# A token's two expert outputs ordered by expert number, and the first half of them read back ahead of the second

### What is the reference?

```python
x = x + _L0_gnn_ref(_layernorm(x, axis=-1), adj, L0_gnn_W, L0_gnn_a)      # x: (32, 256, 128)
x = x + _L0_ffn_ref(_layernorm(x, axis=-1), Wg, bg, W1, b1, W2, b2)
# _L0_ffn_ref
gate_logits = xf @ Wg + bg                     # (8192, 8)
top_w, top_i = jax.lax.top_k(gate_logits, 2)
top_w = jax.nn.softmax(top_w, axis=-1)
w_dense = jnp.sum(jax.nn.one_hot(top_i, E) * top_w[..., None], axis=1)
out = jnp.zeros_like(xf)
for e in range(8):
    h = jax.nn.gelu(xf @ W1[e] + b1[e], approximate=False)     # H = 512
    out = out + w_dense[:, e:e + 1] * (h @ W2[e] + b2[e])
```

### What was edited?

When a token is routed, VectorE also notes whether its best expert has a higher number than its second best (`swapped`, from f = 8 - expert number). The tags of such a token's two rows are exchanged, so the first half of `expert_out` now holds the output of the lower-numbered expert, which is one of 0 to 6, and the weights are exchanged to match (`w_slot`). From the running sum of tiles an expert, VectorE computes how many tiles of each of the eight `y_sb` slots belong to experts 0 to 6 (`early_landed`). SyncE waits for that many to land, reads the first half in 4 chunks of 1 MB, then waits for all scatters and reads the second half in 16 chunks, each to its own place. VectorE adds the whole first half after its last output tile and then the second half, and chunks are stored as they are finished. The three `Fori` loops of the last stage are unrolled.

```diff
-        y_row = sb("y_row", [P, 2, TT], U32)
+        y_row = sb("y_row", [P, 2, TT])
...
-        yf = wf[:, :].rearrange("p (s c t d) -> p s c t d", s=YS, c=2, t=FT)
+        y_low = wf[:, :].rearrange("p (t d) -> p t d", d=D)
+        y_high = [w[:, :].bitcast(F32).rearrange("p (t d) -> p t d", d=D) for w in (w1h, w1l, w2h, w2l)]
...
+            sp.wait_ge(s_early, 1)
+            landed = [sp.value_load(early_landed[0:1, k:k + 1], min_val=16, max_val=16 * TH * (NT // YR + 1))
+                      for k in range(YR)]
+            for k in range(YR):
+                sp.wait_ge(s_ysc[k], landed[k])
+                sp.sem_inc(s_sturn, 1)
+            for q in range(YH):
+                at = slice(q * (TT // YH), (q + 1) * (TT // YH))
+                sp.dma_start(y_low[:, at, :], y_v[:, 0, at, :]).then_inc(s_ylow[q], 16)
+
             for k in range(YR):
                 sp.wait_ge(s_ysc[k], 16 * TH * len(range(k, NT, YR)))
-
-            def load_y(q, k):
-                for c in range(2):
-                    sp.dma_start(yf[:, k, c, :, :], y_v[:, c, bass.ds(q * FT, FT), :]).then_inc(s_yl[k], 16)
-
-            for k in range(YS):
-                load_y(k, k)
-            with sp.Fori(1, FC // YS) as r:
-                for k in range(YS):
-                    sp.wait_ge(s_fin, r * YS + (k + 1 - YS))
-                    load_y(r * YS + k, k)
+            for q in range(FC):
+                sp.dma_start(y_high[q // 4][:, q % 4 * FT:(q % 4 + 1) * FT, :], y_v[:, 1, q * FT:(q + 1) * FT, :]
+                             ).then_inc(s_yhigh[q], 16)
...
-            with act.Fori(0, FC) as q:
+            for q in range(FC):
                 act.wait_ge(s_fin, q + 1)
-                act.dma_start(out_v[:, bass.ds(q * FT, FT), :], X[:, bass.ds(q * FT, FT), :]).then_inc(s_out, 16)
+                act.dma_start(out_v[:, q * FT:(q + 1) * FT, :], X[:, q * FT:(q + 1) * FT, :]).then_inc(s_out, 16)
...
                 dve.tensor_tensor(gap[:, bass.ds(l * BT, BT)], m2[:, :], m1[:, :], ALU.subtract)
+                rout(dve.tensor_tensor(swapped[:, bass.ds(l * BT, BT)], f1[:, :], f2[:, :], ALU.is_lt))
...
-                dve.tensor_copy(pack[:, :, :, D].bitcast(U32), y_row[:, :, bass.ds(l * BT, BT)])
+                for c, step in enumerate((TOK, -TOK)):
+                    dve.scalar_tensor_tensor(pack[:, c, :, D].bitcast(U32), swapped[:, bass.ds(l * BT, BT)],
+                                             float(step), y_row[:, c, bass.ds(l * BT, BT)], ALU.mult, ALU.add)
...
+            lt(dve.tensor_tensor(gap[:, :], wts[:, 1, :], wts[:, 0, :], ALU.subtract))
+            lt(dve.tensor_tensor(swapped[:, :], swapped[:, :], gap[:, :], ALU.mult))
+            dve.tensor_tensor(w_slot[:, 0, :], wts[:, 0, :], swapped[:, :], ALU.add)
+            dve.tensor_tensor(w_slot[:, 1, :], wts[:, 1, :], swapped[:, :], ALU.subtract)
+            lt(dve.tensor_scalar(early[:, :], slot_pad[:, :], cum[:, 3, E - 2:E - 1], None, ALU.add))
+            lt(dve.tensor_scalar(early[:, :], early[:, :], YR.bit_length() - 1, None, ALU.arith_shift_right))
+            dve.tensor_scalar(early_landed[:, :], early[:, :], float(16 * TH), 16.0, ALU.mult, ALU.max
+                              ).then_inc(s_early, 1)
...
-            def finish(q, k, loaded):
-                dve.wait_ge(s_yl[k], loaded)
-                for c, done_ in enumerate((s_fin0, s_fin)):
-                    if c:
-                        dve.wait_ge(s_fin0, q + 1)
-                    for t in range(FT):
-                        xt = X[:, bass.ds(q * FT + t, 1), :].rearrange("p o d -> p (o d)")
-                        last = dve.scalar_tensor_tensor(xt, yf[:, k, c, t, :], wts[:, c, bass.ds(q * FT + t, 1)], xt,
-                                                        ALU.mult, ALU.add)
-                    last.then_inc(done_, 1)
-
-            with dve.Fori(0, FC // YS) as r:
-                for k in range(YS):
-                    finish(r * YS + k, k, r * 32 + 32)
+            def add(q, slot_, y):
+                for t in range(FT):
+                    n = q * FT + t
+                    last = dve.scalar_tensor_tensor(X[:, n, :], y[:, t, :], w_slot[:, slot_, n:n + 1], X[:, n, :],
+                                                    ALU.mult, ALU.add)
+                return last
+
+            for q in range(FC):
+                if q % (FC // YH) == 0:
+                    dve.wait_ge(s_ylow[q // (FC // YH)], 16)
+                add(q, 0, y_low[:, q * FT:(q + 1) * FT, :]).then_inc(s_low, 1)
+            for q in range(FC):
+                dve.wait_ge(s_low, q + 1)
+                dve.wait_ge(s_yhigh[q], 16)
+                add(q, 1, y_high[q // 4][:, q % 4 * FT:(q % 4 + 1) * FT, :]).then_inc(s_fin, 1)
```

More of the change, by code:

```diff
@@ L60, in graph_moe @@
     FT = TT // FC
-    YS = 8
+    YH = 4
     assert D == P and GT == 2 and C == 4
@@ L153, in graph_moe @@
         wts = sb("wts", [P, 2, TT])
+        swapped = sb("swapped", [P, TT])
+        w_slot = sb("w_slot", [P, 2, TT])
+        slot_pad = sb("slot_pad", [P, YR])
+        early = sb("early", [P, YR], I32)
+        early_landed = sb("early_landed", [P, YR], I32)
         cnt = sb("cnt", [P, E])
@@ L233, in graph_moe @@
         s_ysc = [sem(f"s_ysc{i}") for i in range(YR)]
-        s_yl = [sem(f"s_yl{i}") for i in range(YS)]
-        s_fin0 = sem("s_fin0")
+        s_early = sem("s_early")
+        s_ylow = [sem(f"s_ylow{i}") for i in range(YH)]
+        s_yhigh = [sem(f"s_yhigh{i}") for i in range(FC)]
+        s_low = sem("s_low")
         s_fin = sem("s_fin")
@@ L358, in _ @@
                       allow_small_or_imprecise_dtypes=True)
-            pool.iota(y_row[:, :, :], pattern=[[TOK, 2], [P, TT]], base=0, channel_multiplier=1)
+            pool.iota(y_row[:, :, :], pattern=[[TOK, 2], [P, TT]], base=0, channel_multiplier=1,
+                      allow_small_or_imprecise_dtypes=True)
+            pool.iota(slot_pad[:, :], pattern=[[-1, YR]], base=YR - 1, channel_multiplier=0,
+                      allow_small_or_imprecise_dtypes=True)
             pool.iota(tau[:, :], pattern=[[1, TAB]], base=0, channel_multiplier=0,
@@ L784, in end @@
                     assert self.n == self.each, self.n
-            NORM, ATT, ROUT = 15, 2, 17
+            NORM, ATT, ROUT = 15, 2, 18
             norm, att, rout = Own(s_vn, NORM), Own(s_va, ATT), Own(s_vr, ROUT)
```

### What does the profiler show before the change?

One profiled execution on the slowest core, in us unless ns is written; L12 is line 12 of the kernel. 1 busy time (PEld: TensorE's weight loads), 2 busy tenths in 40 slices (PEclk: granted clock), 3 DMA queues, 4 the chain that ended last, 5 costly groups with the idle time before them and its releaser, 6 DMA issues.

```text
span 538.9 us, 12316 instructions
## 1 busy us (share of the span) xinstructions
PE 334.7 (62%) x3465; PEld 306.5 (57%) x3465; DVE 436.1 (81%) x1304; ACT 312.4 (58%) x713; POOL 317.3 (59%) x302
## 2 busy tenths in 40 slices
PE   1646839393939485230029999999999999910000
PEld 1535739392938474230018999999999999910000
DVE  5988999989998889868009999998999999910897
ACT  3478888788888958311017767776776777600000
POOL 2000128787878788886723777777777777774000
PEclk9768797788879787755559999999999999975555
DMA  8963041424223111111425655554454443112996
GB/s 264 320 154 119 0 123 42 157 58 143 89 75 114 50 44 47 44 44 49 127 50 72 109 100 106 109 105 98 94 92 96 95 84 75 51 42 78 334 345 181
DMA packets 115313, 58.98 MB, mean 109 GB/s; under 512 B 63995, under 2 KB 108960, under 8 KB 115252
## 3 DMA queue, kind: packets, MB, share of 16 engines
q1 hardware_dynamic: 97872, 36.63, 28.8%
q0 software_dynamic: 8640, 16.87, 10.5%
q10 hardware_dynamic: 8740, 4.72, 2.9%
HBM read 25.85 MB, written 23.94 MB: 92 GB/s over the span
## 4 chain that ended last, share of the span: by engine, by line
POOL 51%; issue 29%; DVE 5%; DMA 5%; SPq 3%; PE 2%; ACT 2%; DVEq 1%; POOLq 1%; ACTq 0%
POOL expert_rows L369 25%; POOL expert_out L392 22%; DVE X L1116 4%; DMA X<-in_x_dram 3%; SPq L290 2%; POOL w1l L378 2%; POOL w2l L378 2%; DMA wf<-expert_out 1%; DVEq L1116 1%; POOLq L392 1%; PE bank L619 1%; ACT xn L412 1%; PE bank L628 1%; SPq L286 1%; SPq L284 1%
## 5 line engine op out<-in xcount | busy, mean ns | idle before, releaser
L392 POOL DMA_INDIRECT expert_out<-y_sb,tag x142 | 158.0, 1113 | 60.9 <-issue 42.7
L562 ACT ACTIVATE S<-bank,b1T,inv 128x256 f32<-128x256 f32 x284 | 137.4, 564 | 82.4 <-PE bank L723 82.2
L737 PE MATMUL bank<-w2h,adj_sb 128*128 x568 | 100.2, 219 | 1.3 <-DVE hl L1087 1.2
L738 PE MATMUL bank<-w2l,adj_sb 128*128 x568 | 99.8, 219 | 0.0
L739 PE MATMUL bank<-w2h,hl 128*128 x568 | 99.8, 219 | 0.0
L721 PE MATMUL bank<-xT,w1h 128*128 128x256 f16 x284 | 78.4, 276 | 31.9 <-DMA xT<-expert_rows 31.9
L1087 DVE SCALAR_TENSOR_TENSOR hl<-S,scale,adj_sb 128x1024 f16<-128x1024 f32 x71 | 91.2, 1284 | 2.5
L1085 DVE TENSOR_SCALAR adj_sb<-S,scale 128x1024 f16<-128x1024 f32 x71 | 61.9, 872 | 35.2 <-ACT S L562 32.5
L369 POOL DMA_INDIRECT expert_rows<-pack_even,target_even x64 | 68.7, 1074 | 36.3 <-issue 18.3
L369 POOL DMA_INDIRECT expert_rows<-pack_odd,target_odd x64 | 68.4, 1069 | 23.0 <-issue 20.0
L723 PE MATMUL bank<-xT,w1l 128*128 128x256 f16 x284 | 78.3, 276 | 0.0
(11 more groups left out here) (147 smaller groups left out, 678.0 us busy)
## 6 DMA issues: line engine op xcount, KB each, us to landing
adj_sb<-in_adj_dram SPq DMA_DIRECT2D x8, 1024.0 KB
wf<-expert_out SPq DMA_DIRECT2D x32, 256.0 KB, 5.8
X<-in_x_dram SPq DMA_DIRECT2D x8, 512.0 KB, 7.8
out_dram<-X ACTq DMA_DIRECT2D x16, 256.0 KB, 5.8
expert_out<-y_sb,tag POOLq DMA_INDIRECT x142
wf<-in_L_ffn_W_dram SPq DMA_DIRECT2D x1, 2048.0 KB, 12.8
xT<-expert_rows SPq DMA_TRANSPOSE x71
tag<-expert_rows SPq DMA_DIRECT2D x71, 1.0 KB
```

What stands on the lines that cost most here:

```text
L392: pool.indirect_dma_start(y_d[:, :], bass.IndirectOffsetOnAxis(ap=tag[:, s % TS, half, :].bitcast(U32), axis=0), y_sb[:, s % YR, half * P: ...
L562: ins = act.activation(hid[:, k, c * T:(c + 1) * T], Z[k][c // 2][:, (c % 2) * T:(c % 2 + 1) * T], ACT.Gelu, bias=b1T[:, bass.ds(e * C + c ...
L737: pe.matmul(y, hh[:, u % 4, at], hi, start=(c == 0), stop=False)
L738: pe.matmul(y, hh[:, u % 4, at], lo, start=False, stop=False)
```

### What were the times without the change?

| | |
|---|---|
| median of 3 runs | 540.44 us (539.71 to 540.45) |
| profiled execution, its own time | 540.64 us |
| span of its profile | 538.9 us |
| mean granted TensorE clock | 0.807 |
| VectorE busy | 436.1 us (81%) |
| TensorE matmuls busy | 334.7 us (62%) |
| GpSimd busy | 317.3 us (59%) |
| ScalarE busy | 312.4 us (58%) |

### Did it help?

The edit cost 0.56% of the run time.

The changed kernel takes 543.68 us (median of 7 runs, 541.75 to 545.20) against 540.44 us before (7 runs, 539.71 to 540.80). The ratio is 1.0056 with a 95% interval of 1.0037 to 1.0075: slower, by 3.2 us, where 525.0 us was forecast. The profiled execution took 545.20 us, with a span of 543.1 us (before: 540.64 and 538.9), so the two traces differ by 4.2 us. It is the slowest of the seven, and another 0.4 us of its time lies outside the span.

What follows compares the result with a forecast made beforehand. Bound by GpSimd's serial scatters, then reads after the last lands, then adding and storing with DMA full and VectorE nearly full. 540.4 - 18 (tail) + 3 (reordering 2.5, held scatters 0.5) = 525.4, say 525.0 us, range 521.0 to 529.0.

Steps and rivals of the forecast that it cites:

- The step that failed: Before the last stage: 64 early adds, 18 to 19 us, fit in VectorE's 23.1 us wait and end near 498 us.
- The strongest counter-case: Last scatters: early reads at full DMA rate stall them by more than 20 us, giving 545 us; slower had 3%.
- The start of the early reads: Before the last scatters end: early reads fit from 460 to 480 us, where DMA engines are only 16% busy.
- The tail: After the last scatter: 8.39 MB at 345 GB/s needs 24.3 us, ending at 520.9 us against 538.9, minus 18.
- first and last latency: In the last stage's transfers: about 1.5 us added to 495.1 + 24.3 us.
- The cost of the reordering: Eight routing batches: a linked comparison and one more small VectorE operation, 0.3 us a batch, 2.5 us given back.
- The sum: Whole kernel: 540.4 - 18 + 3 = 525.4, said as 525.0 us, range 521.0 to 529.0.

### Why was the prediction wrong?

The kernel got slower by 0.56% where a gain of 2.9% had been forecast. The step that failed is the one that called VectorE's time between its last output tile and the second half's arrival free, and put the first half's 64 adds into it at no cost to any other engine. VectorE was idle there, but GpSimd was not: it was still issuing the last scatters, and the end waits for them. What the runs showed in its place is a collision of the two engines that costs 13.9 us.

**The main cause.** During the 64 gapless adds with both inputs in SBUF, one of GpSimd's scatters lasted 14.92 us instead of 0.98 us, and the last one started at 512.21 us. That is 13.9 us on the path that sets the end, against the 16.7 us that the shorter tail saves; with the 7.0 us by which the last scatters came later anyway, the traces are 4.2 us apart. Three changes to the kernel show it. With the adds kept and the early reads left out, a scatter still lasted 15.44 us and the kernel 543.3 us, and the scatter ended 0.86 us behind the last add, as it did in the changed kernel. With the adds spaced, one every 0.389 us instead of every 0.264 us, every scatter beside them took at most 1.05 us and the kernel 533.0 us. With the adds as dense as ever but one of their inputs in PSUM, the scatters took 0.98 us and the kernel 528.5 us. The DMA traffic of the early reads held no scatter at all: with the adds held back and the reads kept, at 374 to 384 GB/s, the scatters took 0.98 us and the kernel 535.8 us. (The kernels with the reads left out, with the adds held back and with the PSUM input were run once each; the length of the scatter, 0.98 us or 15, tells them apart, and not the few microseconds by which runs of one kernel differ.)

The Trainium skill says in "SBUF — State Buffer", section "Who interferes with whom", that a VectorE instruction with two SBUF inputs contends with a GpSimd instruction that reads SBUF, because its second input comes through a read interface that the two engines share. The runs agree: 14.92 and 15.44 us with both inputs in SBUF, 0.98 us with one in PSUM. Which of the scatter's own accesses to SBUF was held, no run isolates.

**It could be read from the trace of the kernel before.** In the routing stage the two engines already met, in these lines of the timeline:

```profile
104.49 2.48 DVE L849 SCALAR_TENSOR_TENSOR S<-S 128x512 f32<-128x512 f32 x4
...
104.57 3.23 POOL L369 DMA_INDIRECT expert_rows<-pack_odd,target_odd  x1 [0.30 <-issue]
...
108.11 0.95 POOL L369 DMA_INDIRECT expert_rows<-pack_odd,target_odd  x1 [0.30 <-issue]
```

Four VectorE operations with two SBUF inputs run without a gap until 106.97 us, and the scatter that started beside them lasts 3.23 us instead of 0.95; it ends 0.83 us behind them. The chain of waits lists one such scatter, of 2.54 to 3.23 us, in each of six batches from 79 us on. The rows taken for the prediction gave these scatters as a group with a mean of 1.1 us, and it was not asked why some were three times as long as the rest. And the kernel before never ran its adds beside a scatter, since it read nothing back before all had landed, so its own adds gave no sign.

**The strongest counter-case had the right victim and the wrong culprit.** The prediction named a stall of the last scatters as the way to a slower kernel, at 545 us and 3%, but by the DMA traffic of the early reads. The stall came, and nearly the same time with it, but from the adds; that the 545 us of this case and the measured time are 1.3 us apart is luck, as its stall was put at over 20 us and cost 13.9.

**The start of the early reads.** They were forecast for 460 to 480 us. They were issued from 483.06 us, and VectorE could start adding only at 489.00 us. The reads wait for the last rows of experts 0 to 6, and SyncE waited for output scatters until then. The reads were issued 2.9 us behind the start of the 128th of the 142 scatters (480.13 us), which points to 64 of the 71 tiles; an equal share for each expert would be 62. Before the change the 128th scatter starts at 473.28 us, so most of the window from 460 to 480 us was never open to the reads, and the later scatters took another 7 us. The forecast also took VectorE's wait ahead of its first add as 23.1 us; that is the sum of its waits for reads ahead of all adds, and the first alone is 22.7 us. So the adds ended at 505.89 us, not 498 us. Without the stall this costs little: in the kernel with the PSUM input the first half's adds ended at 503.47 us and the second half's followed at once, to 520.74 us.

**The tail.** Forecast: 18 us shorter, bound by 8.39 MB at 345 GB/s. Measured: 16.7 us shorter. From the start of the last scatter to the end it took 30.9 us, where the forecast amounts to 29.6, and the transfers ran at 345 GB/s only from about 525 us on, at 237 and 322 GB/s before. That step held but for these 1.3 us; its 1.5 us for the first and last latency were read from no row, and no run shows them by themselves.

**The cost of the reordering.** Forecast: 2.5 us. With the reordering alone the kernel took 543.99 us, a ratio of 1.0070, that is 3.8 us (2.2 to 5.3), an interval that still holds the 2.5. The new operations themselves are as short as was thought (0.16 us for the comparison, 0.24 us for the two tag operations in place of a copy of 0.17 us).

In one slow routing batch of the changed kernel the rest came from TensorE: its idle time grew from 2.17 to 3.36 us, its granted clock was 0.50 (1.2 GHz) behind it instead of 1.00 (2.4 GHz), a pair of its matmuls took 1.06 instead of 0.60 us, and VectorE had a gap of 1.32 us ahead of its next operation on their result, where it had 0.26. That happened in part of the batches only: of the five that lie between GpSimd's six long scatters, three took about 27 us in the profiled run of the changed kernel, and one with the reordering alone.

The traces of all seven kernels bear out the link between clock and length. Of the first three of the five batches (21 in all), the seven with that pair of matmuls at 1.06 us took 26.8 to 27.3 us, the 14 with it at 0.60 us took 25.6 to 26.1 us, and the kernel before had none of the slow kind. In the last two batches the lower clock cost little: 25.7 us, against 24.8 to 25.7. The length of TensorE's idle stretch does not decide by itself which kind a batch is: 1.87 us stood ahead of a slow pair and 2.65 us ahead of a fast one. No run changed the clock or the idle stretch alone, so what tips a batch stays open.

The forecast also gave 0.5 us to the early reads for holding up the last scatters. The runs show nothing of it: beside the reads alone the scatters kept their 0.98 us.

**The sum.** Without the collision (the kernel whose early adds take one input from PSUM) the time was 528.5 us, at the upper end of the range of 521 to 529 us and 3.5 us over the forecast of 525.0: there the tail was 17.0 us shorter instead of 18, the last scatter started 4.6 us later instead of 3, and the remaining 0.9 us are time outside the span, rounding and the spread of the runs. The collision put the changed kernel outside the range, and on the other side of the kernel before.

### What carries over to other kernels?

An idle engine is free room only if what it will run there does not touch what a busy neighbour on the critical path needs: before moving VectorE work with two SBUF inputs beside GpSimd's indirect DMAs, look for GpSimd instructions that last several times their usual time, and for what VectorE did during them. Where the work has to overlap, leave gaps between the instructions (533.0 us here, against 543.7) or take one input from PSUM (528.5 us, in a kernel whose PSUM banks did not hold the expert outputs, so that the cost of bringing them there is not in it); and a wait for all scatters before a gapless train costs less (535.8 us, one run) than letting the two collide.

### What did the runs show of the hardware?

- A gapless train of two-input VectorE operations stops a GpSimd scatter for as long as the rest of the train lasts, not for one instruction: 14.92 us under 64 adds of 0.35 us each, and 3.23 us under four operations that took 2.48 us together. The scatter then needs 0.83 to 0.86 us more, nearly all of its usual 0.98 us, so it seems to have done almost nothing until then. The profile shows both engines as fully busy meanwhile.
- Adds that each wait for the one before, with gaps of about 0.04 us, are enough to avoid it: the eight scatters that started beside them took 0.98 to 1.05 us.
- The train of adds does not take hold at once. In the changed kernel two scatters passed in 1.06 and 1.01 us during its first 2.8 us, and in the one without early reads the stall began 2.3 us after the first add. In the routing stage of the kernel before, a scatter that started 0.08 us after the first of the four larger operations was held. What lets some pass stays open.
